# A delta-rule layer: the filter of v on TensorE, earlier beta sigmoids, chunk sums read from PSUM, and products nobody reads round the norms

### What is the reference?

```python
def _causal_dwconv(x, w):              # four taps, one filter per channel
    ...
    return jnp.moveaxis(jax.nn.silu(y), 1, 2)
q = _causal_dwconv(x @ Wq, conv_q).reshape(Bx, Lx, NH, HD)
k = _causal_dwconv(x @ Wk, conv_k).reshape(Bx, Lx, NH, HD)
v = _causal_dwconv(x @ Wv, conv_v).reshape(Bx, Lx, NH, HD)
q = q / jnp.linalg.norm(q, axis=-1, keepdims=True)
k = k / jnp.linalg.norm(k, axis=-1, keepdims=True)
beta = jax.nn.sigmoid(x @ Wb)
...
W = jnp.einsum('bnij,bnjhd->bnihd', T, Kb)      # T: inverse of a triangle per chunk of 64
U = jnp.einsum('bnij,bnjhd->bnihd', T, Vb)      # Kb = K * beta, Vb = V * beta
def chunk_step(S, inp):                         # only the diagonal of S is used
    q_i, k_i, w_i, u0 = inp
    Sd = jnp.diagonal(S, axis1=-2, axis2=-1)
    u_i = u0 - w_i * Sd[:, None]
    ...
    S = S + jnp.einsum('bchd,bche->bhde', k_i, u_i)
```

### Which lines change?

Four things, all in `layer_delta`.

- **v's filter on PE.** Filtering a projection with taps is the same as summing four projections of shifted inputs, each with its weight columns scaled by one tap. At the layer's start PE turns Wv, ACT scales it by each of the four taps (`wv_turned`), PE turns the four pieces back, and ACT copies them out (`wv_taps`). Then v of each batch element is four products that accumulate in one bank, shifted by 0 to 3 columns, and ACT applies Silu straight from the bank into `s3`. DVE filters q and k only.
- **Early beta.** The four beta products follow the first batch element's q, k and v, and ACT applies their sigmoids there; v times beta moves ahead of the norms' reciprocals on DVE.
- **Chunk sums from PSUM.** W and U of each batch element get a bank of their own (b and 4 + b). DVE copies only the first four columns of each chunk (`w_first`, `u_first`) and multiplies straight from the bank; the eight copies to `wT` and `uT` are gone.
- **Unread products.** PE issues 14 `idle_products` when the last filter is done and before the lengths, and 12 when the first root is there.

The core of the diff, with the context lines and the semaphores' declarations cut:

```diff
@@ -2005,6 +2005,8 @@
+        wv_turned = sb("wv_turned", [P, TAPS, D])
+        wv_taps = sb("wv_taps", [D, TAPS, D])
...
@@ -2015,7 +2017,9 @@
-        prod = sb("prod", [P, T])
+        prod = sb("prod", [P, 2, T])
+        w_first = sb("w_first", [P, B, NCH, B])
+        u_first = sb("u_first", [P, B, NCH, B])
...
@@ -2024,11 +2028,11 @@
-        uT = beta
...
@@ -2098,14 +2102,20 @@
+            act.wait_ge(loaded_w, 16 * NW)
+            act.wait_ge(wv_first, 1)
+            for j in range(TAPS):
+                act.activation(wv_turned[:, j, :], k.bank[4][:, 0:D], ACT.Copy, scale=cw[:, 2, j:j + 1]).then_inc(wv_scaled, 1)
+            act.wait_ge(wv_second, 1)
+            act.activation(wv_taps[:].rearrange("p j d -> p (j d)"), k.bank[5][:], ACT.Copy).then_inc(wv_ready, 1)
...
-                for i in range(3):
-                    act.wait_ge(conv_ready, b * 3 + i + 1)
+                for i in range(2):
+                    act.wait_ge(conv_ready, b * 2 + i + 1)
...
-                    act.wait_ge(act_ready, b * 3 + i + 1)
+                    act.wait_ge(act_ready, b * 2 + i + 1)
...
@@ -2113,13 +2123,17 @@
-                    act.activation(xp[:, i, b, TAPS - 1:], k.bank[4 + n % 4][:], ACT.Copy).then_inc(in_copied, 1)
-                if b:
+                    if i == 2:
+                        act.activation(s3[:, i, b, :], k.bank[4 + n % 4][:], ACT.Silu).then_inc(v_ready, 1)
+                    else:
+                        act.activation(xp[:, i, b, TAPS - 1:], k.bank[4 + n % 4][:], ACT.Copy).then_inc(in_copied, 1)
+                if b == 0:
+                    for c in range(B):
+                        act.wait_ge(beta_done, c + 1)
+                        act.activation(beta[:, c, :], k.bank[c][:], ACT.Sigmoid).then_inc(beta_ready, 1)
+                else:
...
-            for b in range(B):
-                act.wait_ge(beta_done, b + 1)
-                act.activation(beta[:, b, :], k.bank[b][:], ACT.Sigmoid).then_inc(beta_ready, 1)
...
@@ -2134,9 +2148,6 @@
-                act.wait_ge(wu_done, b + 1)
-                act.activation(wT[:, b, :], k.bank[b % 2][:], ACT.Copy).then_inc(w_copied, 1)
-            for b in range(B):
...
@@ -2149,8 +2160,8 @@
-                for i in range(3):
-                    dve.wait_ge(in_copied, b * 3 + i + 1)
+                for i in range(2):
+                    dve.wait_ge(in_copied, b * 2 + i + 1)
...
@@ -2158,7 +2169,12 @@
-            dve.wait_ge(act_ready, 3 * B)
+            for b in range(B):
+                dve.wait_ge(v_ready, b + 1)
+                dve.wait_ge(beta_ready, b + 1)
+                dve.tensor_tensor(s3[:, 2, b, :], s3[:, 2, b, :], beta[:, b, :], ALU.mult).then_inc(vb_ready, 1)
+            dve.wait_ge(act_ready, 2 * B)
+            dve.wait_ge(v_ready, B)
...
@@ -2170,8 +2186,6 @@
-            for b in range(B):
-                dve.tensor_tensor(s3[:, 2, b, :], s3[:, 2, b, :], beta[:, b, :], ALU.mult).then_inc(vb_ready, 1)
...
@@ -2200,14 +2214,11 @@
-                dve.tensor_copy(uT[:, b, :], k.bank[2 + b % 2][:]).then_inc(u_copied, 1)
-            dve.wait_ge(u_copied, B)
-            dve.wait_ge(w_copied, B)
...
-            for src, dst in ((wT, ka), (uT, kbv)):
-                for b in range(B):
-                    link(dve.tensor_tensor(prod[:], s3[:, 1, b, :], src[:, b, :], ALU.mult))
-                    link(dve.tensor_reduce(dst[:, b, :], prod[:].rearrange("p (n c) -> p n c", c=CH), AX_X, ALU.add))
+                for i, (bank, dst, start) in enumerate(((k.bank[b], ka, w_first), (k.bank[4 + b], kbv, u_first))):
+                    dve.tensor_copy(start[:, b, :, :], bank[:].rearrange("p (n c) -> p n c", c=CH)[:, :, 0:B])
+                    link(dve.tensor_tensor(prod[:, i, :], s3[:, 1, b, :], bank[:], ALU.mult))
+                    last = dve.tensor_reduce(dst[:, b, :], prod[:, i, :].rearrange("p (n c) -> p n c", c=CH), AX_X, ALU.add)
+                link(last)
...
@@ -2219,9 +2230,9 @@
-                last = dve.tensor_tensor(u0[:, b, :, :], first(wT[:])[:, b], sdb, ALU.mult)
+                last = dve.tensor_tensor(u0[:, b, :, :], w_first[:, b, :, :], sdb, ALU.mult)
...
-            link(dve.tensor_tensor(u0[:], first(uT[:]), u0[:], ALU.subtract))
+            link(dve.tensor_tensor(u0[:], u_first[:], u0[:], ALU.subtract))
...
@@ -2242,20 +2253,41 @@
+            pe.wait_ge(loaded_w, 16 * NW)
+            pe.transpose(k.bank[4][:, 0:D], w3[:, 2, :], k.ident[:]).then_inc(wv_first, 1)
+            pe.wait_ge(wv_scaled, TAPS)
+            for j in range(TAPS):
+                last = pe.transpose(k.bank[5][:, j * D:(j + 1) * D], wv_turned[:, j, :], k.ident[:])
+            last.then_inc(wv_second, 1)
...
-            pe.wait_ge(loaded_w, 16 * NW)
+            pe.wait_ge(wv_ready, 1)
...
-                        pe.wait_ge(in_copied, n - 3)
-                    pe.matmul(k.bank[4 + n % 4][:], w3[:, i, :], k.xnT[:, b * T:(b + 1) * T], start=True, stop=True).then_inc(in_done, 1)
-            pe.wait_ge(wbr_ready, 1)
-            for b in range(B):
-                pe.matmul(k.bank[b][:], wbr[:].rearrange("p h d -> p (h d)"), k.xnT[:, b * T:(b + 1) * T], start=True, stop=True).then_inc(beta_done, 1)
+                        bb, ii = (n - 4) // 3, (n - 4) % 3
+                        if ii == 2:
+                            pe.wait_ge(v_ready, bb + 1)
+                        else:
+                            pe.wait_ge(in_copied, bb * 2 + ii + 1)
+                    bank = k.bank[4 + n % 4]
+                    if i < 2:
+                        pe.matmul(bank[:], w3[:, i, :], k.xnT[:, b * T:(b + 1) * T], start=True, stop=True).then_inc(in_done, 1)
+                    else:
+                        for back in range(TAPS):
+                            last = pe.matmul(bank[:, back:T], wv_taps[:, TAPS - 1 - back, :], k.xnT[:, b * T:(b + 1) * T - back],
+                                             start=(back == 0), stop=(back == TAPS - 1))
+                        last.then_inc(in_done, 1)
+                if b == 0:
+                    pe.wait_ge(wbr_ready, 1)
+                    pe.wait_ge(norm.xnT_ready, B)
+                    for c in range(B):
+                        pe.matmul(k.bank[c][:], wbr[:].rearrange("p h d -> p (h d)"), k.xnT[:, c * T:(c + 1) * T], start=True, stop=True)\
+                          .then_inc(beta_done, 1)
...
-            pe.wait_ge(in_copied, 3 * B)
+            pe.wait_ge(in_copied, 2 * B)
+            pe.wait_ge(v_ready, B)
...
@@ -2268,9 +2300,13 @@
+            pe.wait_ge(conv_ready, 2 * B)
+            k.idle_products(pe, 14, 3)
...
+            pe.wait_ge(root_ready, 1)
+            k.idle_products(pe, 12, 3)
...
@@ -2336,10 +2372,7 @@
-                if b >= 2:
-                    pe.wait_ge(w_copied, b - 1)
-                    pe.wait_ge(u_copied, b - 1)
-                for src, bank in ((kbn, k.bank[b % 2]), (vbn, k.bank[2 + b % 2])):
+                for src, bank in ((kbn, k.bank[b]), (vbn, k.bank[4 + b])):
...
```

More of the change, by code:

```diff
@@ L2031, in layer_delta @@
         order, pool_order = sem("order"), sem("pool_order")
+        wv_first, wv_scaled, wv_second, wv_ready, v_ready = sem("wv_first"), sem("wv_scaled"), sem("wv_second"), sem("wv_ready"), sem("v_ready")
         in_done, in_copied, conv_ready, act_ready = sem("in_done"), sem("in_copied"), sem("conv_ready"), sem("act_ready")
@@ L2039, in layer_delta @@
                                                                           sem("yT_done"), sem("m_ready"), sem("mT_ready"))
-        t_ready, wu_done, w_copied, u_copied = sem("t_ready"), sem("wu_done"), sem("w_copied"), sem("u_copied")
+        t_ready, wu_done = sem("t_ready"), sem("wu_done")
         qk_ready, qk_done, o_ready, osq_ready, on_done, oroot_ready, on_ready, out_done = (
```

### What does the profiler show before the change?

How to read it: one execution, slowest core, us unless ns; L and a number is a source line. 1 busy time by engine, 2 the same in 40 slices (tenths; PEclk the granted TensorE clock), 3 DMA queues, 4 the chain that set the end, 5 groups by cost and what they waited for, 6 DMA issues and landing times. The chain is left out here.

```text
span 1681.5 us, 26802 instructions
## 1 busy us (share of the span) xinstructions
PE 1382.7 (82%) x9088; PEld 941.8 (56%) x9088; DVE 1180.0 (70%) x2866; ACT 774.6 (46%) x1412; POOL 731.4 (43%) x921
## 2 busy tenths in 40 slices
PE   4699999956996539997799898899994588389998
PEld 3333333244884327873477676677872377276886
DVE  5877777456556674558799898697778644769776
ACT  2277777730222221216887664545554311064654
POOL 3833332025642017620088787066672141006665
PEclk9699999968997869998899999999997699589999
DMA  1244240000100000100011110564530000164543
GB/s 39 65 116 130 77 139 24 2 26 13 38 26 12 0 26 26 38 13 19 22 45 41 35 45 20 214 134 123 134 105 7 0 1 1 25 216 120 139 131 106
DMA packets 77883, 104.76 MB, mean 62 GB/s; under 512 B 25185, under 2 KB 43121, under 8 KB 77233
## 3 DMA queue, kind: packets, MB, share of 16 engines
q1 hardware_dynamic: 77760, 103.23, 21.7%
HBM read 92.81 MB, written 10.39 MB: 61 GB/s over the span
## 5 line engine op out<-in xcount | busy, mean ns | idle before, releaser
L526 DVE CUSTOM_DVE_ANT_1 la_neg<-bank,la_table 128x512 f32<-128x512 f32 x256 | 166.4, 688 | 41.5 <-PE bank L617 40.8
L1699 POOL TENSOR_TENSOR lh_h_low<-lh_hidden,lh_h_high 128x512 fp32r<-128x512 f32 x84 | 111.3, 1327 | 161.9 <-ACT lh_h_high L1732 161.6
L1412 DVE TENSOR_TENSOR_SCAN le_h<-le_keep,bank 128x512 f32<-128x512 f32 x128 | 152.2, 1209 | 24.0 <-issue 19.6
L1497 PEld LDWEIGHTS bank<-le_diag,le_dtxT 128*128 128x128 f32 x1024 | 125.6, 191 | 57.8 <-issue 41.7
L1699 POOL TENSOR_TENSOR lf_h_low<-lf_hidden,lf_h_high 128x512 fp32r<-128x512 f32 x84 | 111.1, 1325 | 106.6 <-ACT lf_h_high L1732 106.3
L1497 PE MATMUL bank<-le_diag,le_dtxT 128*128 128x128 f32 x1024 | 132.4, 277 | 21.2 <-DVE le_h L1412 13.6
L453 ACT ACTIVATE la_probT<-bank 128x512 f32<-128x512 f32 x256 | 135.6, 605 | 11.4 <-PE bank L636 9.3
L1722 ACT ACTIVATE bank<-bank 128x512 f32<-128x512 f32 x144 | 83.7, 582 | 62.0 <-PE bank L1887 60.3
L1345 ACT ACTIVATE le_keep<-le_dt,le_A 128x512 f32<-128x512 f32 x128 | 87.1, 711 | 17.5 <-DVE le_h L1412 17.5
L1255 POOL TENSOR_TENSOR le_hc<-le_h,le_c_row 128x512 f32<-128x512 f32 x64 | 81.4, 1272 | 30.0 <-issue 20.5
L48 PE MATMUL bank<-ident 128*128 128x512 bf16 x142 | 45.2, 489 | 59.0 <-DVEq L830 40.4
(11 more groups left out here) (570 smaller groups left out, 3611.7 us busy)
## 6 DMA issues: line engine op xcount, KB each, us to landing
lf_weight<-lf_scratch SPq DMA_DIRECT2D x128, 128.0 KB, 3.0
lh_weight<-lh_scratch SPq DMA_DIRECT2D x128, 128.0 KB, 3.2
le_c_row<-le_scratch SPq DMA_DIRECT2D x32, 256.0 KB, 3.1
la_table<-la_scratch SPq DMA_DIRECT2D x4, 1792.0 KB, 7.0
lf_weight<-lf_scratch SPq DMA_DIRECT2D x64, 64.0 KB, 2.2
lh_weight<-lh_scratch SPq DMA_DIRECT2D x64, 64.0 KB, 2.2
la_bias_parts<-la_scratch_parts SPq DMA_DIRECT2D x12, 248.0 KB, 6.2
lb_w1s<-in_L_ffn_w_dram SPq DMA_DIRECT2D x8, 256.0 KB, 2.8
```

The lines of the kernel that those rows point to most:

```text
L526: dve.tensor_tensor_reduce(out=neg[:, u % 2, :].rearrange("p (c i) -> p c i", i=P), in0=k.bank[u % RING1][:].rearrange("p (c i) -> p c i", ...
L1412: dve.tensor_tensor_scan(h[:, i, :], keep[:, i, :], k.bank[4 + q % 2][:], 0.0, ALU.mult, ALU.add).then_inc(scanned, 1)
L1497: last = pe.matmul(k.bank[4 + q % 2][:, j * P:(j + 1) * P], dtxT[:, (g * G2 + bb) * TPB + j, c, :], diag[:, d % DIAGS, j, :], start=True, ...
L1699: pool.tensor_tensor(h_low[:, u % RING, :], hidden[:, u % RING, :], h_high[:, u % RING, :].bitcast(F32), ALU.subtract)\
```

### How long did it take before?

| what | us |
|---|---|
| median of three runs | 1680.47 |
| lowest and highest of them | 1678.34, 1684.89 |
| the profiled execution | 1683.24 |
| its span in the trace | 1681.5 |
| PE busy | 1382.7 (82%) |
| DVE busy | 1180.0 (70%) |
| ACT busy | 774.6 (46%) |
| POOL busy | 731.4 (43%) |

### Did it help?

Faster: a run takes 0.64% less time than it did.

The change runs in 1672.98 us (median of 8 runs, 1666.01 to 1680.25); the kernel before, run beside it on the same chip or shown before, in 1684.31 (8 runs, 1675.8 to 1687.7). The ratio is 0.9936 with a 95% interval of 0.9916 to 0.9957. The forecast of 1668.4 was a ratio of 0.9928 to the 1680.47 it was made against, inside the interval; the measured median lies in the range.

What follows compares the result with a forecast made beforehand. The delta layer was taken as a chain bound in turn by DVE's filters, sigmoid and root waits, PE, then U's copies and chunk sums. Terms -5.4 (steps 1 to 3), -0.2, -6.5 sum to -12.1 us: 1668.4 us, range 1663 to 1676.

Steps and rivals of the forecast that it cites:

- Step 1: Start of the layer: waiting for all loads and turning v's weights puts the first projection 2.9 us later (bounds 1.1 to 4.4).
- Step 2: Filters on DVE: four of twelve go, 11.2 us, but idle gaps of 2.8 and 1.3 remain; last ends 3.9 us earlier.
- slower rival: Projections on PE: at half clock PE becomes the bound, +10.3 us, 1690.8 us; chance 0.05.
- Step 3: Last filter to first reciprocal: sigmoids leave, 14 unread products (4.56 us) enter; 8.0 us becomes 6.5.
- Step 4: Reciprocals to W and U: the twelve products may spare DVE's wait for the spread of k, -0.2 us (0 to 0.44).
- Step 5: Chunk sums: own banks and sums from PSUM take 18.4 us to 11.9, -6.5 us (5.2 to 8.0 gained).
- first rival: Added waits eat the gain: start 4.4, 14 products at half clock, sums 3.3 a batch element; -6.5 us, 1674.0; chance 0.15.

Runs made afterwards that it cites:

- early_weights2: The change with Wv and v's taps loaded first on their own semaphore, ACT's scalings still behind the norm's root; 1666.87 us in a single run.
- no14: The change without the 14 unread products ahead of the lengths; 1669.04 us, ratio 0.9919.
- qk_first: The change with PE's and ACT's lists reordered, q and k of the first two batch elements ahead of the first v; 1668.33 us in a single run.
- late_beta_no14: no14 with beta's products behind all projections and its sigmoids behind the last squares, as in the kernel before; 1669.82 us in a single run.
- no12: The change without the 12 unread products beside the first reciprocal; 1670.39 us in a single run.
- sums_only: The kernel before with only the chunk sums from PSUM added; 1676.74 us, ratio 0.9951.
- v_on_dve: The change with v filtered by DVE again; early sigmoids, unread products and chunk sums kept; 1677.25 us, ratio 0.9957.
- early_weights: The change with Wv and v's taps loaded first on their own semaphore and scaled by ACT ahead of the norm's root; 1674.08 us in a single run.

### Why was the prediction right, and where its sizes were off?

**Step 1 (start, +2.9) was the one mis-sized term: +3.7 to the first projection, and 0.5 more to the first filter.** The mechanism was right: PE waits for the last load, and early_weights2, which changes that wait and the loads' order alone, brings the first projection back to 10.13. The size failed in two places, the last load's landing and the chain behind it. The load landed 8.0 us after the layer's start, not 7.6; SP's issues of `lg_gc` took 2.17 instead of the 1.89 of the earlier trace rows:

```profile
1270.78 2.17 SPq L2063 DMA_DIRECT2D lg_gc<-in_L_attn_b_g_dram  x4
```

The landing varies without an edit: in the five kernels with the same loads PE's first turn, which waits for the last of them, comes 7.04 to 8.05 after the layer's start. The chain behind it does not: from that turn to the first projection all five take 6.08 or 6.09, where my chain had 5.6. PE's timeline in no14, the earliest of them:

```profile
1267.72 0.47 PE L2257 MATMUL bank<-ident,lg_w 128*128 128x128 f32 x1 [8.09 <-DMA lg_gc<-in_L_attn_b_g_dram]
...
1273.81 1.91 PE L2276 MATMUL bank<-xnT,lg_w 128*128 128x512 f32 x4
```

I had shaved 0.2 off for a rising clock that rose later: the turns ran at half clock, and in the change the first products in part too, with 0.65 granted in 1280 to 1282, so the first q and k (the four rows of 2.42) took half a microsecond longer than the later pairs' 1.88, and the first filter came 2.30 after the first projection instead of 1.76 (1.78 in no14).

**Step 2 (filters end 3.9 earlier): 2.8.** Counted from the first projection it is 28.8 against a forecast of 28.5, with gaps of 2.91 and 1.23 for 2.8 and 1.3. Of the 1.1 that is missing to 3.9, 0.8 is step 1's, and the other 0.3 lies within the 0.5 by which the first filter came later behind that projection. That the gaps come from the order of the lists is shown by qk_first, which closes them. PE kept the full clock through the projections, 1.00 from 1282 to 1308, so the slower rival did not occur. The Trainium skill (TensorE: Matmul & The Clock Gate, section "A second HAM failure mode: psum-queue depth-cycling") reports of one kernel, with bf16 products that cycle through PSUM banks, that the clock swings; the trace of these 28 f32 products, of which all but beta's go through a ring of four banks, does not show it.

The tables cost what the earlier trace rows said: 1286.79 to 1288.09 from load to sigmoid. The second q was not held up by them: ACT's copy of it started at 1290.47 behind 0.26 us of waiting for PE. The Trainium skill (ScalarE: Activation LUTs, section "What ACT_TABLE_LOAD costs") has a drain of about the load's own length with each load; the trace shows none here either.

**Step 3 (8.0 becomes 6.5): 6.53.** The fourteen products took 4.59, forecast 4.56, and ran from the last filter on; the clock went from 0.67 to 0.50 and to 0.97 as in the last layer. The lengths followed at full clock. That it came out to hundredths is in part luck: the same fourteen products took 5.70 to 5.95 in three other kernels and 3.18 in a fourth. What the prediction did not weigh, and no14 shows, is that leaving the fourteen out is 2.0 better: half-clock lengths cost 0.9, the products 2.8. Nor did it see that the sigmoids' 3.6 leave this path only to come back as DVE's gaps (late_beta_no14), though both numbers stood in its steps 2 and 3.

**Step 4 (-0.2): -0.3,** but not for its reason: the wait for k's spread is still 0.44 in the change and in no12 alike. PE's timeline in the change has that spread wait for DVE's multiplications of q, so products ahead of it do not bring it forward:

```profile
1322.85 3.83 PE L2301 MATMUL bank<-lg_root,lg_to_head 4*128 4x512 f32 x8 [2.71 <-DVE lg_s L2184]
```

What became shorter is PE's turns of v times beta, 3.02 us from their start to A's before (granted clock 0.76) and 2.73 in the change (0.88), 2.73 in no12 too and 3.19 in no14. That varies without an edit: the 0.3 is luck.

**Step 5 (-6.5): -6.6,** the largest and the surest: 18.42 became 11.81, 2.95 a batch element where 3.0 was forecast, and it stands alone in sums_only.

The rest of the layer is 0.36 shorter, which no step had: the output projection's products took 5.80 instead of 6.16 us, with no edit there (5.34 to 6.38 in the other kernels). The sum is -4.3 to the reciprocal, -0.3, -6.6 and -0.4: -11.6, where -12.1 was forecast. So 0.7 of the 11.6 comes from stretches that vary without an edit, and hides as much of step 1's miss. The first rival (-6.5) fell with steps 3 and 5: the start did cost close to its price, but the fourteen products did not run at half clock throughout in the change, and the sums did not take 3.3 a batch element. The products came near half clock in v_on_dve, early_weights and early_weights2, so that part of the rival was closer than I thought. The ground I gave for it, half clock in every stretch with little work, was read too widely: the earlier trace rows has 0.50 and 0.55 in two such stretches but 0.68 in the chunk sums, where PE was busy 6.14 of 18.50 us, and in the change the sums show 0.93.

Put on one after another, the parts take from the layer 7.1 (chunk sums: 6.6, and 0.5 that varies at its start), give back 0.3 (sigmoids and unread products, from sums_only to v_on_dve) and take 4.75 (from v_on_dve to the change; 2.8 of it v's filter, the rest the fourteen products' varying time and what lies behind the reciprocal): 11.6. Taken out of the whole one at a time, the fourteen products cost 2.0 at their place and the twelve nothing; with the fourteen out, the early sigmoids are worth nothing.

### What carries over to other kernels?

When an engine's work is moved to another to relieve it, ask in what order the new engine delivers: here 4.1 of the 11.2 us that the filters gave up went into two gaps, and 3.7 into a wait for weights that had been loaded late because nobody had needed them early. Two edits of a bundle may cancel each other, so each is tried alone, and unread products are priced on the chain they stand in: here a half-clock stage of 2.7 us was cheaper than one of 1.9 that starts 2.8 later because of the products. An edit that reorders ACT's list is checked for where its table loads end up.
